# Post-norm attention block: first keys and queries from 32-bit pieces, rows kept in PSUM, both ends in a new order

### Which function is being tuned?

```python
# x: (2, 512, 512); 32 query heads, 8 key/value heads, head size 128
q, k, v = x @ Wq, x @ Wk, x @ Wv                  # 4 query heads share one key/value head
scores = where(causal, q @ k.T * 128**-0.5, -inf)
attn = softmax(scores) @ v @ Wo
z = layernorm(x + attn)                           # no gain, no bias
base = z @ W_base.T + b_base
w = sparsemax(z @ W_router + b_router)            # 8 experts
h = einsum("bsd,edr->bser", z, lora_A)            # rank 16
out = layernorm(z + base + einsum("bser,bse,ero->bso", h, w, lora_B))
```

### What does the change do?

The first key projection and the four first query projections (batch 0, group 0) multiply the 32-bit pieces as they came from memory, four matmuls each, and the scales are applied when PSUM is read. The base weight gets a one on its diagonal (the row itself is then in the product), and the bias comes in by a matmul with ones, so the row before the second layer norm stands whole in PSUM; the sums of `zt` on GpSimd and of `F` on VectorE go away. Tiles 0 to 3 and 54 to 63 no longer follow the loop but two fixed lists. The warm-up goes from 36 products to 5, and the load of `rows` comes later. Some splits move between VectorE and GpSimd.

```diff
-    yield ("consts",)
-    yield ("rows",)
-    yield ("most", "k", 0)
...
-    yield ("warm", 19)
-    yield ("turn", "A")
-    yield ("factor", "A")
-    yield ("warm", 17)
...
+    yield from FIRST_STEPS
+    for t in range(4, 54):
...
+    yield from LAST_STEPS
...
+FIRST_STEPS = (
...
+    ("fetch", "wo", 0, 3), ("most", "x", 0, 2), ("consts",), ("warm", 5), ("most", "x", 0, 0), ("most", "x", 0, 1), ("most", "k", 0), ("K", 0),
+    ("Q", 0, 0), ("most", "q", 0), ("bits", "B"), ("turn", "B"), ("bits", "A"), ("turn", "A"), ("factor", "A"), ("wq", 0, 0), ("factor", "B"),
+    ("most", "v", 0), ("most", "x", 1), ("Q", 0, 1), ("x", 0, 1), ("wk", 0), ("K_lo", 0), ("Q_lo", 0, 0), ("x", 0, 0), ("fetch", "wk", 1),
+    ("Q", 0, 2), ("x", 0, 2), ("bits", "C"), ("Q", 0, 3), ("Q_lo", 0, 1), ("S", 0, 0), ("S", 0, 1), ("exp", 0, 0), ("S", 0, 2), ("S", 0, 3),
+    ("turn", "C"), ("factor", "C"), ("exp", 0, 1), ("x", 0, 3), ("S", 1, 0), ("rows",), ("inv", 0, 0), ("wv", 0, 1), ("wv", 0, 0), ("S", 1, 1),
...
+LAST_STEPS = (
...
+    ("st1", 6), ("W", 63, 1), ("W", 63, 2), ("W", 63, 3), ("zt", 5), ("fin", 2), ("fin", 3), ("st1", 7), ("R", 4), ("sp", 4), ("ln1", 6),
+    ("base", 4, 0, 4), ("R", 5), ("sp", 5), ("ln1", 7), ("ht", 4), ("zt", 6), ("base", 5, 0, 4), ("F", 4), ("R", 6), ("zt", 7), ("base", 6, 0, 4),
+    ("R", 7), ("sp", 6), ("ht", 5), ("ht", 6), ("base", 7, 0, 3), ("sp", 7), ("F", 5), ("st2", 5), ("fin", 4), ("ht", 7), ("F", 6),
+    ("base", 7, 3, 4), ("F", 7), ("st2", 6), ("fin", 5), ("fin", 6), ("st2", 7), ("fin", 7),
+)
+FIRST = [("K", 0), ("Q", 0, 0), ("Q", 0, 1), ("Q", 0, 2), ("Q", 0, 3)]
...
+                    if ("K", u) in FIRST:
+                        pe.wait_ge(*fetched("wk", 0))
+                        for c in range(C):
+                            pe.wait_ge(*fetched("x", b, c))
+                            made = eng.matmul(out, raw_of("wk", (0,))[:, c * 128:(c + 1) * 128], raw_of("x", (b, c)), start=c == 0, stop=c == C - 1)
+                        made.then_inc(sems["K"], 1)
+                        continue
...
-                    eng.activation(kT[:, u % 2, 0, :], psum("K", u)[:, :], ACT.Copy, scale=DOWN).then_inc(sems["kT_hi"], 1)
+                    if ("K", *key) in FIRST:
+                        act.wait_ge(*done("first_scale", u, "k"))
+                    eng.activation(kT[:, u % 2, 0, :], psum("K", u)[:, :], ACT.Copy, scale=product_scale("K", u)).then_inc(sems["kT_hi"], 1)
...
+                    if name == "wb":
+
+                        pool.wait_ge(*fetched("wb", *key))
+                        diagonal = raw_of(name, key)[:, 128 * key[0]:128 * (key[0] + 1)]
+                        eng.tensor_tensor(out=diagonal, in0=diagonal, in1=ident[:, :], op=ALU.add).then_inc(sems["with_one"], 1)
...
-                elif name == "zt":
-                    k, = key
-                    pool.wait_ge(*done("bb"))
-                    pool.wait_ge(*done("zt", k))
-                    eng.tensor_tensor(out=y[:, k, :], in0=y[:, k, :], in1=bb[:, :], op=ALU.add).then_inc(sems["zb"], 1)
...
-                    dve.wait_ge(*done("F", k))
-                    eng.tensor_tensor(out=y[:, k, :], in0=psum("base", k)[:, :], in1=y[:, k, :],
-                                      op=ALU.add).then_inc(sems["y2"], 1)
...
-                    eng.bn_stats(st[:, n, :], y[:, k, :]).then_inc(sems["st2_bn"], 1)
+                    eng.bn_stats(st[:, n, :], psum("base", k)[:, :]).then_inc(sems["st2_bn"], 1)
...
+                    if c0 == 0:
+                        pe.wait_ge(*done("ones_r"))
+                        pe.wait_ge(*done("bb64_lo"))
+                        eng.matmul(psum("base", k)[:, :], ones_r[:, :], bb64[:, :], start=True, stop=False)
```

### What did one profiled run look like?

How to read it: one execution, slowest core, us unless ns; L and a number is a source line. 1 busy time by engine, 2 the same in 40 slices (tenths; PEclk the granted TensorE clock), 3 DMA queues, 4 the chain that set the end, 5 groups by cost and what they waited for, 6 DMA issues and landing times.

```text
span 730.4 us, 11327 instructions
## 1 busy us (share of the span) xinstructions
PE 687.0 (94%) x3686; PEld 367.3 (50%) x3686; DVE 580.0 (79%) x1531; ACT 437.4 (60%) x1071; POOL 250.0 (34%) x225
## 2 busy tenths in 40 slices
PE   7886999999999999999999999999999999788885
PEld 6443555455554545454545455555545444345554
DVE  6767888877898689778897789778987876768566
ACT  3537675677557765766566765776576757644122
POOL 1712573048102670246004820282025500422232
PEclk9998999999999999999999999999999999989998
DMA  9235328242933355433823182437423335323001
GB/s 314 89 88 158 73 52 211 47 96 45 224 79 52 79 151 110 73 73 85 218 57 82 39 229 45 101 44 180 80 62 71 73 72 160 77 46 80 14 30 72
DMA packets 200778, 71.80 MB, mean 98 GB/s; under 512 B 169744, under 2 KB 192784, under 8 KB 200720
## 3 DMA queue, kind: packets, MB, share of 16 engines
q1 hardware_dynamic: 199376, 70.04, 40.3%
q10 hardware_dynamic: 1344, 1.05, 0.5%
HBM read 27.02 MB, written 2.10 MB: 40 GB/s over the span
## 4 chain that ended last, share of the span: by engine, by line
PE 60%; DVE 23%; ACT 8%; issue 6%; DMA 2%; SPq 1%; POOL 0%; DVEq 0%; POOLq 0%; ACTq 0%
PE bank L1164 16%; PE bank L1119 15%; PE bank L1154 10%; PE bank L1141 9%; DVE p L995 7%; PE bank L1130 4%; DVE pr L977 3%; ACT p L857 3%; DVE rowmax L923 3%; PE bank L1106 2%; PE bank L1192 2%; ACT pr L847 2%; DVE oT L1001 1%; DVE qT L910 1%; DVE ri L986 1%
## 5 line engine op out<-in xcount | busy, mean ns | idle before, releaser
L758 POOL TENSOR_SCALAR raw<-raw,scale_of 128x512 f32<-128x512 f32 x74 | 122.0, 1648 | 353.5 <-ACT wq L814 314.4
L847 ACT ACTIVATE pr<-pr,mx 128x128 f32<-128x128 f32 (+3 forms) x256 | 142.8, 558 | 127.9 <-DVE mx L977 124.3
L857 ACT ACTIVATE p<-pr,ri 128x128 f16<-128x128 f32 (+3 forms) x256 | 129.3, 552 | 92.3 <-DVE ri L986 88.8
L995 DVE SCALAR_TENSOR_TENSOR p<-pr,ri,p 128x128 f16<-128x128 f32 (+3 forms) x256 | 147.9, 618 | 38.9 <-ACT p L857 38.9
L1119 PE MATMUL bank<-xT,wq 128*128 128x512 f16 x768 | 174.1, 379 | 0.7 <-POOL xT L761 0.4
L977 DVE CUSTOM_DVE_ANT_0 pr<-bank,mask,back_of 128x128 f32<-128x128 f32 (+3 forms) x256 | 138.5, 543 | 37.7 <-PE bank L1141 36.5
L1141 PE MATMUL bank<-kT,qT 128*128 128x128 f16 (+3 forms) x768 | 146.0, 303 | 12.4 <-DVE mx L977 10.6
L1119 PEld LDWEIGHTS bank<-xT,wq 128*128 128x128 f16 x768 | 74.9, 98 | 89.4 <-POOL xT L761 0.9
L1154 PE MATMUL bank<-pT,v 128*128 128x512 f16 x480 | 119.1, 379 | 0.0
L1141 PEld LDWEIGHTS bank<-kT,qT 128*128 128x128 f16 x768 | 71.1, 99 | 79.0 <-DVE mx L977 16.7
L1164 PE MATMUL bank<-wo_odd,oT 128*128 128x512 f16 x384 | 96.6, 388 | 7.4 <-DVE oT L1001 7.4
(11 more groups left out here) (109 smaller groups left out, 687.0 us busy)
## 6 DMA issues: line engine op xcount, KB each, us to landing
raw<-in_wo SPq DMA_DIRECT2D x32, 256.0 KB, 5.3
raw<-in_wq SPq DMA_DIRECT2D x30, 256.0 KB, 4.3
raw<-in_wk SPq DMA_DIRECT2D x8, 256.0 KB, 5.0
raw<-in_wv SPq DMA_DIRECT2D x8, 256.0 KB, 6.5
y<-in_x SPq DMA_DIRECT2D x1, 2048.0 KB, 13.7
pT<-p SPq DMA_TRANSPOSE x128, 3.2
out<-y SPq DMA_DIRECT2D x8, 256.0 KB, 2.0
pT<-in_xT SPq DMA_DIRECT2D x6, 256.0 KB, 7.5
```

The costliest lines, as they stand in the source:

```text
L758: eng.tensor_scalar(raw_of(name, key), raw_of(name, key), scale[0], None, ALU.mult).then_inc(sems["scaled"], 1)
L847: eng.activation(pr[:, t % 2, h, 0:w], pr[:, t % 2, h, 0:w], ACT.Exp, bias=mx[:, k:k + 1], scale=-1.0, accum_out=rs[:, k:k + 1]).then_inc( ...
L857: eng.activation(halves_of_probs(t, h)[0], pr[:, t % 2, h, 0:w], ACT.Copy, scale=ri[:, 1, k:k + 1]).then_inc(sems["p_hi"], 1)
L995: made = eng.scalar_tensor_tensor(out=lo, in0=pr[:, t % 2, h, 0:w], scalar=ri[:, 1, k:k + 1], in1=hi, op0=ALU.mult, op1=ALU.subtract)
```

### What were the times without the change?

| | |
|---|---|
| time, median of 3 runs | 735.16 us (733.16 to 737.03) |
| the profiled execution's own time | 732.22 us |
| its span | 730.4 us |
| TensorE busy, matmuls | 687.0 us (94%) |
| VectorE busy | 580.0 us (79%) |
| ScalarE busy | 437.4 us (60%) |
| GpSimd busy | 250.0 us (34%) |
| chain that ended last | PE 60%, DVE 23%, ACT 8%, issue 6% |

### What did the forecast say?

The prediction took TensorE to bound the kernel, with gains only at its two ends: 735 us less 5 at the start less 7 at the end, about 723 us, 8 in 10 between 711 and 735.

### What happened to the run time?

Faster: a run takes 4.3% less time than it did.

The changed kernel takes 702.59 us (median of 4 runs, 702.54 to 704.19) against 734.16 us before (732.49 to 737.03 in the same comparison): ratio 0.9571, 95% interval 0.9536 to 0.9607, 31.6 us faster. The profiled execution took 702.54 us with a span of 700.7 us. The forecast was 723 us, with 711 to 735 as its range.

The account below looks back on a forecast made before the run.

Parts of the forecast that it names:

- That TensorE sets the pace: Whole kernel: TensorE is busy for 687.0 of 730.4 us, so time can be won only at the two reordered ends.
- The size of the end: Last 131 us, 26 of them idle: other matmuls fill waits and VectorE sums go, against bias matmuls; 7 us net gain.
- The clock's share: At the end, 640 to 660 us: the clock fell to 0.83, beside 2.5 us of idle time.
- The size of the start: First 70 us: little won directly by the 32-bit products, the rest by better packing; 4 to 6 us gain.
- the 32-bit price: At the start: five 32-bit projections cost 23 us, perhaps 17 at a steadier clock, against 13 us in fp16.
- better packing of 50 to 70 us: Late in the start: 7.4 us of idle TensorE and a clock of 0.83 there, to be packed better.
- The slower case: Both ends: dear 32-bit products, late scores and in-order engines waiting lose about 3 us, giving 741 us; slower had chance 0.09.
- The second part's sums and the bias matmul: At the end: each row loses a 0.69 us VectorE sum against a 0.23 us bias matmul, 1.8 us for 8 rows.

### Why was the prediction wrong?

**The main cause.** The new order of tiles 54 to 63 and of the closing part makes most of the gain. With everything else as changed and only that order put back the kernel took 731.28 us against 702.59: 28.7 us. With the GpSimd and VectorE sums in place in both kernels, the order alone moves 728.17 to 704.98 us: 23.2 us. Taken one after another from the kernel before, the new start brings 5.8 us, the order at the end 23.2 and the rows kept in PSUM 2.4, which makes 31.4 of the 31.6 us. What goes is mostly TensorE's idle time. Progress can be read from the y sums, VectorE's sum of each tile's output projection into its row block: between the y sum of tile 53 and TensorE's last product of the closing chain, TensorE idles 18.5 us before and 1.9 after, and its busy time falls by 4.9 us while the mean granted clock rises from 0.96 to 1.00. Both kernels with the old order put back show the old waits again (7.4 and 7.5 us before the output projection). The order was tested as a whole; that its other tiles' matmuls fill the old waits is read from the traces, and no single step of it was tested.

**That TensorE sets the pace: right.** The larger gains and losses show as idle TensorE or as busy time at a lower granted clock: 16.7 and 4.9 us of the end's gain, and at the start the idle times below.

**The size of the end: the step that failed.** The forecast saw 26 us of idle TensorE in the last 131 (the trace has 25.3 in 130.4), and the 7.4 us in front of the output projection, and gave the end 7 us net. It measured 21.6 us. The forecast took about a quarter of the idle time as recoverable, without going through the waits one by one. The closing chain of 8.2 us stayed, and 16.0 of the 18.5 us of idle time ahead of it were three kinds of wait for VectorE results in an in-order queue: 7.4 us for the split of oT (the attention's output) ahead of the output projection, 4.3 for the split of hwT (lora A's output times the routing weights) ahead of lora B, 4.3 for the first layer norm ahead of its transpose. Matmuls of other tiles and row blocks stood behind them in the list. TensorE had 106 us of work for that stretch and got through it in 108. The mechanism was named correctly and sized at a third of what it measured. The clock's share was seen (0.83 in 640 to 660 us) but got no term of its own in the sum.

**The size of the start: too small by about a third, and the 32-bit price right.** Forecast 4 to 6 us. The y sum of tile 53 stands 8.1 us earlier, and with the start of before put back the kernel took 710.19 us, 7.6 more. The five 32-bit projections were estimated at 17 to 23 us and took 19.3; they were to run from 8 us to 28 and ran from 6.5 to 25.6. What they buy was judged rightly, little by themselves: put into the old list in place of most of the warm-up they made the kernel 8.7 us slower than the old fp16 start (718.87 against 710.19), because VectorE's splits and maxima then came too late and TensorE waited 6.6 us in one place. Moving the splits behind tile 0's scores made it worse still (726.19 us), with one wait of 11.2 us. Up to the y sum of tile 4 TensorE idles 16.1 us in the kernel before, 9.4 in the changed one, 23.3 with the 32-bit products in the old list and 29.7 with the splits moved as well. The forecast looked for the gain in better packing of 50 to 70 us; TensorE's waits for VectorE's masking and maxima of scores, which made 7.3 us of idle time there before, are 0.8 us in the changed kernel and 7.2 with the 32-bit products in the old list. So the products alone do not make the start's gain, and the new list around them does its part; which steps of the list carry it stays open. New lists with fp16 products were not tried, as the list puts the first products ahead of the splits that fp16 needs, so what the products add to the list is not shown either.

**The slower case.** It was named as in-order engines waiting for one another, at 741 us. With the new lists it did not happen. The two other orders that were tried with the 32-bit products had just those waits, so the mechanism was real: it is the order around the products that decides.

**The second part's sums and the bias matmul: small, and of no use in the closing chain.** The forecast set a VectorE sum of 0.69 us for each row block, one of them in the closing chain, against a bias matmul of 0.23 us. The changed kernel's closing chain shows one bias matmul, at 0.23 us, and rows kept in PSUM are worth 2.4 us net (704.98 us with the sums back). The 0.69 us sum that left the closing chain brought nothing there: the chain behind TensorE's last product is 8.19 us in both kernels. The last normalization took 0.55 us from SBUF and takes 0.81 from PSUM, and from its end to the span's end pass 2.84 us instead of 2.43; together that gives 0.67 of the 0.69 us back. The two forms, before and then after (start us, us, what, idle before):

```profile
727.42 0.55 DVE L1067 TENSOR_SCALAR y<-y,mv,rstd 128x512 f32<-128x512 f32 x1 [1.27 <-POOL rstd L783]
```

```profile
697.05 0.81 DVE L1039 TENSOR_SCALAR y<-bank,mv,rstd 128x512 f32<-128x512 f32 x1 [1.41 <-POOL rstd L731]
```

The Trainium skill, "VectorE: DVE Perf Modes", section "Why PSUM operands drop a tier", says that a PSUM operand keeps VectorE out of the mode that reads an SBUF tensor through two ports; the pair agrees with it in direction (0.55 and 0.81 us).

### What carries over to other kernels?

When the engine that bounds a kernel idles in an in-order list, list its waits by releaser and ask for each whether work that is already ready stands behind it. If so, count the whole wait as recoverable, plus the time at the lower clock after it, and leave out only the closing chain that has no other work beside it (here the last 8.2 us). In this kernel that count gives 16.0 us of waits and, as an estimate from 111.2 us of busy time at a mean clock of 0.96, about 4.4 us more, against 21.6 us measured. That is one kernel, and the count says nothing on whether an order without the waits can be found. A change that makes an engine's first work possible earlier brought nothing here until the engine's next work was ready too: the same five products were part of a gain of 7.6 us in one order and cost 8.7 and 16.0 us in two others.

### What did the runs show of the hardware?

A wait in front of TensorE can be paid for again through the clock. With the old order at the end and rows in PSUM, TensorE waited 3.25 us and its next 12 products took 5.33 us instead of 2.75, at a granted clock of 0.50; from tile 53's y sum to the end the granted clock was 0.91 and the busy time 119.2 us, against 0.99 and 108.4 us for the same products in the changed kernel. When TensorE had no matmul from 30 to 40 us (32-bit products in the old list, splits behind the first scores), the clock stood at its lower level, 1.2 of 2.4 GHz, through the next ten microseconds:

```profile
40.00:50.00 10.00, 2.67 (x13) 1.78 (x14) 8.77 (x18) 3.78 (x6) 8.81 (x6) 0.50 0.01 2
```

The Trainium skill, "TensorE: Matmul & The Clock Gate", section "What's actually happening", calls the lower clock the default state that activity lifts; the traces agree on the activity, with 0.50 after the idle stretch and 1.00 in the end that no longer waits. They do not show the lower clock as the default: the row of the first 5 us of the changed kernel reads 1.00.
